# Transposing h by VectorE instead of TensorE in the support stage of a two-layer graph convolution

### What does this kernel compute?

```python
# x (2048, 512), adj (2048, 2048), weight (512, 512), bias (512), all float32
h = relu(layernorm(x))
x = x + adj @ (h @ weight) + bias            # layer 0; "support" is h @ weight
h = relu(layernorm(x))
a = (adj + adj.T) * 0.5 + eye
d = sum(a, axis=1) ** -0.5                   # 0 where the sum is not positive
x = x + (adj @ (d[:, None] * a * d[None, :])) @ h    # regrouped: adj @ (norm_adj @ h)
return x
```

### Which lines change?

From tile 4 on, x is loaded a second time in slices of 128 features, so that each partition block of 32 holds one slice of 32 rows, and VectorE's 32x32 transpose alone gives h transposed. The mean then has to stand in another layout: VectorE writes it times a mask into `mean_parts`, one small matmul per two tiles spreads it, and ScalarE copies it out of PSUM. ScalarE centres in four activations of 128 columns, one per row block. GpSimd makes `hT_lo`. VectorE adds the bias in layer 1, from `bias_rows`. The first four tiles are still transposed by TensorE; the weight rows are taken in the order that the slices give.

```diff
     x_rows = x.rearrange("(q t a) d -> q a t d", q=G, a=B)
+    x_slices = x.rearrange("(r t a) (q n) -> q a t r n", r=G, a=B, q=G)
+    w_rows = weight.rearrange("(q c b) d -> q b c d", q=G, c=ND)
     out_rows = out.rearrange("(q t a) d -> q a t d", q=G, a=B)
...
         res = sb("res", [P, NT, D])
+        EARLY = 4
         X_GROUPS = ((0, 1), (1, 2), (2, 3), (3, 4), (4, 6), (6, 8), (8, 12), (12, 16))
+        SLICE_GROUPS = ((4, 5), (5, 6), (6, 10), (10, 16))
         RSTD_GROUPS = ((0, 2), (2, 4), (4, 8), (8, 12), (12, 16))
...
             if u % H == H - 1:
                 return s_acc, NT + H + G * (u // H + 1)
             return s_unit, NT + u - u // H
+        def in_slices(v):
+            return v.rearrange("p (q c b) -> p q c b", q=G, c=ND)
+        def by_slices(v):
+            return v.rearrange("p (c q b) -> p q c b", c=ND, q=G)
         def unit(t, s):
...
             load_x(0, (0, 1))
             load_x(1, (0, 1))
-            for c in range(ND):
-                sp.dma_start(w_raw[:, c * D:(c + 1) * D], weight[c * P:(c + 1) * P, :]).then_inc(s_w[c], 16)
-            for j in range(2, len(X_GROUPS) - 1):
-                load_x(j)
+            for q in range(G):
+                sp.dma_start(w_raw[group(q), :].rearrange("b (c d) -> b c d", c=ND), w_rows[q, :, :, :]).then_inc(s_w, 16)
+            def load_slices(j):
+                t0, t1 = SLICE_GROUPS[j]
+                for q in range(G):
+                    if t1 - t0 == 1:
+                        sp.dma_start(nxt[group(q), t0, :].rearrange("a (r n) -> a r n", r=G),
+                                     x_slices[q, :, t0, :, :]).then_inc(s_xt[j], 16)
+                    else:
+                        for r in range(G):
+                            sp.dma_start(nxt[group(q), t0:t1, r * P:(r + 1) * P], x_slices[q, :, t0:t1, r, :])\
+                              .then_inc(s_xt[j], 16)
+            load_x(2)
+            load_x(3)
+            load_x(4)
+            load_slices(0)
+            load_slices(1)
+            load_x(5)
+            load_slices(2)
+            load_x(6)
             load_src(0, 0)
-            load_x(len(X_GROUPS) - 1)
+            load_slices(3)
+            load_x(7)
             sp.wait_ge(s_wlo, ND)
             load_src(1, 1)
...
                 nc.gpsimd.affine_select(out=m[:, :], in_=m[:, :], compare_op=ALU.not_equal, fill=v,
                                         base=0, pattern=[[-1, P]], channel_multiplier=1).then_inc(s_ident, 1)
-            def add_bias(t0, n):
-                for t in range(t0, t0 + n):
-                    pool.dma_start(res[:, t, :], bias.rearrange("(a n) -> a n", a=1).broadcast_to([P, D]),
-                                   accum_op=ALU.add).then_inc(s_xb[t // 4], 16)
-            for t in range(0, NT, 4):
-                pool.wait_ge(s_h, t + 4)
-                add_bias(t, 4)
+            nc.gpsimd.memset(same_all[:, :], 0.0).then_inc(s_mask, 1)
+            nc.gpsimd.memset(neg_mask[:, :], 0.0).then_inc(s_mask, 1)
+            pool.wait_ge(s_mask, 2)
+            for r in range(G):
+                nc.gpsimd.memset(neg_mask[B * r:B * (r + 1), r:r + 1], -1.0).then_inc(s_mask, 1)
+            pool.wait_ge(s_mask, 2 + G)
+            for c in range(G):
+                for q in range(G):
+                    block_of = same_all[:, B * c:B * (c + 1)]
+                    nc.gpsimd.affine_select(out=block_of, in_=block_of, compare_op=ALU.not_equal, fill=1.0, base=-B * q,
+                                            pattern=[[-1, B]], channel_multiplier=1).then_inc(s_mask, 1)
+                    pool.wait_ge(s_mask, 3 + G + G * c + q)
+            for t in range(EARLY, NT):
+                pool.wait_ge(s_hThi, t + 1)
+                nc.gpsimd.tensor_tensor(hT_lo[:, t % 2, :], nxt[:, t % 2, :], hT_hi[:, t % 2, :].bitcast(fp32),
+                                        ALU.subtract).then_inc(s_hTlo, 1)
+            pool.wait_ge(s_sup, NT)
+            pool.dma_start(bias_rows[:, :], bias.rearrange("(a n) -> a n", a=1).broadcast_to([P, D])).then_inc(s_bias, 16)
             nc.gpsimd.memset(col_sum[:, :], 0.0).then_inc(s_cinit, 1)
...
             idle_products(FILL)
             transpose_h(1, 1, False)
             first_supports()
-            support(2, 2, lambda: transpose_h(3, 1), reused=False)
-            support(3, 3, lambda: transpose_h(4, 0), reused=False)
-            with pe.Fori(1, NT // 4 - 1) as i:
-                for e in range(4):
-                    support(4 * i + e, e, lambda: transpose_h(4 * i + e + 1, (e + 1) % 2))
-            for e in range(3):
-                support(NT - 4 + e, e, lambda: transpose_h(NT - 3 + e, (e + 1) % 2))
-            support(NT - 1, 3)
+            def spread_means(t):
+                pe.wait_ge(s_mask, 2 + G + G * G)
+                pe.wait_ge(s_mean, t)
+                if t > EARLY + 2:
+                    pe.wait_ge(s_mean_kept, (t - EARLY) // 2 - 1)
+                else:
+                    pe.wait_ge(s_hTlo, t // 2)
+                nc.tensor.matmul(acc[:, HT + t // 2 % 2, 0:2 * G], same_all[:, :],
+                                 mean_parts[:, t:t + 2, :].rearrange("p t r -> p (t r)"),
+                                 start=True, stop=True).then_inc(s_mean_psum, 1)
+            def before_low(t):
+                if t == 2:
+                    transpose_h(3, 1)
+                if t % 2 == 0 and t + 2 < NT:
+                    spread_means(t + 2)
+            for t in range(2, NT):
+                support(t, t % 4, lambda: before_low(t), reused=t >= 4)
...
             def center(t):
                 act.wait_ge(s_mean, t - 1)
                 act.wait_ge(s_hT, t - 1)
-                nc.scalar.activation(nxt[:, t % 2, :], res[:, t, :], ACT.Relu, bias=neg_mean[:, t:t + 1])\
-                  .then_inc(s_h, 1)
+                nc.scalar.activation(by_slices(nxt[:, t % 2, :]), in_slices(res[:, t, :]), ACT.Relu,
+                                     bias=neg_mean[:, t:t + 1]).then_inc(s_h, 1)
+            def keep_means(t):
+                act.wait_ge(s_mean_psum, (t - EARLY) // 2 + 1)
+                nc.scalar.copy(slice_mean[:, t:t + 2, :].rearrange("p t r -> p (t r)"),
+                               acc[:, HT + t // 2 % 2, 0:2 * G]).then_inc(s_mean_kept, 1)
+            def center_slices(t):
+                for j, (t0, t1) in enumerate(SLICE_GROUPS):
+                    if t == t0:
+                        act.wait_ge(s_xt[j], 16 * G * (1 if t1 - t0 == 1 else G))
+                if t % 2 == 0:
+                    act.wait_ge(s_mean_kept, (t - EARLY) // 2 + 1)
+                for r in range(G):
+                    m = slice(r * P, (r + 1) * P)
+                    ins = nc.scalar.activation(nxt[:, t, m], nxt[:, t, m], ACT.Relu, bias=slice_mean[:, t, r:r + 1])
+                ins.then_inc(s_h, 1)
+            def split_slices(t):
+                act.wait_ge(s_hT, t + 1)
+                act.wait_ge(s_sup, t - 1)
+                nc.scalar.copy(hT_hi[:, t % 2, :], nxt[:, t % 2, :]).then_inc(s_hThi, 1)
             def split_hT(t, par):
...
             HEAD_STEPS = {11: (0, 2), 12: (2, 4), 13: (4, 6), 14: (6, HEAD_BLOCKS)}
             for u in range(2, NT):
-                if u + 1 < NT:
-                    split_hT(u + 1, (u + 1) % 2)
+                if u % 2 == 0 and u + 2 < NT:
+                    keep_means(u + 2)
+                if u == 2:
+                    split_hT(3, 1)
+                elif u + 1 < NT:
+                    split_slices(u + 1)
                 if u + 2 < NT:
-                    center(u + 2)
+                    center_slices(u + 2)
                 split_support(u - 1)
                 if u in (4, 8, 12):
...
                 m = slice(HEAD_BLOCKS * P, N)
                 split_block(t, blk_hi[:, t, m], blk_lo[:, t, m], tr[:, t, m])
+            def add_bias(t):
+                nc.vector.tensor_tensor(res[:, t, :], res[:, t, :], bias_rows[:, :], ALU.add).then_inc(s_xb, 1)
             def take_x1(t, par, n):
                 dve.wait_ge(s_acc, t + 1)
+                dve.wait_ge(s_xb, t + 1)
                 nc.vector.tensor_tensor(res[:, t, :], acc[:, par, :], res[:, t, :], ALU.add).then_inc(s_x1, 1)
                 dve.wait_ge(s_x1, t + 1)
                 tile_stats(t, n)
             def center(t):
-                nc.vector.tensor_scalar(nxt[:, t, :], res[:, t, :], mv[:, t, 0:1], 0.0, ALU.subtract, ALU.max)\
-                  .then_inc(s_h, 1)
+                nc.vector.tensor_scalar(by_slices(nxt[:, t, :]), in_slices(res[:, t, :]), mv[:, t, 0:1], 0.0,
+                                        ALU.subtract, ALU.max).then_inc(s_h, 1)
+            def part_means(t):
+                if t == EARLY:
+                    dve.wait_ge(s_mask, 2 + G)
+                nc.vector.tensor_scalar(mean_parts[:, t, :], neg_mask[:, :], mv[:, t, 0:1], None, ALU.mult)\
+                  .then_inc(s_mean, 1)
+            def transpose_slices(t):
+                dve.wait_ge(s_h, t + 1)
```

(53 more changed lines are left out.)

### Where does the old version spend its time?

One profiled execution on the slowest core, in us unless ns is written; L12 is line 12 of the kernel. 1 busy time (PEld: TensorE's weight loads), 2 busy tenths in 40 slices (PEclk: granted clock), 3 DMA queues, 4 the chain that ended last, 5 costly groups with the idle time before them and its releaser, 6 DMA issues.

```text
span 572.3 us, 9396 instructions
## 1 busy us (share of the span) xinstructions
PE 567.6 (99%) x3168; PEld 497.7 (87%) x3168; DVE 382.5 (67%) x516; ACT 286.0 (50%) x858; POOL 74.7 (13%) x75
## 2 busy tenths in 40 slices
PE   9999999999999999999999999999999999999997
PEld 7888888888888888888888888888999999999997
DVE  6888756565565456975645544489899588768762
ACT  4677796677677573442331521444744333333330
POOL 0433411113113111000000000001220111001000
PEclk9999999999999999999999999999999999999999
DMA  7996999756756558899975665658378888797811
GB/s 229 242 213 149 244 262 285 206 163 214 198 166 220 147 174 194 178 220 222 227 199 162 188 174 176 187 163 221 124 170 205 225 209 243 225 228 169 227 41 37
DMA packets 88033, 110.56 MB, mean 193 GB/s; under 512 B 7616, under 2 KB 56768, under 8 KB 85952
## 3 DMA queue, kind: packets, MB, share of 16 engines
q1 hardware_dynamic: 81056, 97.15, 61.8%
q0 software_dynamic: 6656, 12.58, 12.9%
q10 hardware_dynamic: 288, 0.39, 0.2%
HBM read 89.13 MB, written 20.97 MB: 192 GB/s over the span
## 4 chain that ended last, share of the span: by engine, by line
PE 99%; ACT 0%; DVE 0%; issue 0%
PE acc L465 30%; PE acc L467 30%; PE acc L466 30%; PE acc L484 7%; PE acc L474 1%; PE acc L503 1%; PE acc L561 1%; PE acc L596 0%; ACT hT_hi L714 0%; ACT blk_hi L756 0%; DVE res L1350 0%; DVE part L1039 0%
## 5 line engine op out<-in xcount | busy, mean ns | idle before, releaser
L465 PE MATMUL acc<-act_hi,blk_hi 128*128 128x512 f32 (+2 forms) x768 | 271.7, 354 | 0.0
L467 PE MATMUL acc<-act_hi,blk_lo 128*128 128x512 f32 (+2 forms) x768 | 271.7, 354 | 0.0
L466 PE MATMUL acc<-act_lo,blk_hi 128*128 128x512 f32 (+2 forms) x768 | 271.6, 354 | 0.0
L466 PEld LDWEIGHTS acc<-act_lo,blk_hi 128*128 128x128 f32 x768 | 145.2, 189 | 20.1
L465 PEld LDWEIGHTS acc<-act_hi,blk_hi 128*128 128x128 f32 x768 | 145.2, 189 | 20.0
L467 PEld LDWEIGHTS acc<-act_hi,blk_lo 128*128 128x128 f32 x768 | 145.2, 189 | 19.9
L1000 DVE TENSOR_TENSOR blk_lo<-tr,blk_hi 128x1024 fp32r<-128x1024 f32 (+2 forms) x80 | 115.7, 1446 | 42.2 <-ACT blk_hi L816 20.6
L733 ACT ACTIVATE blk_hi<-tr 128x128 fp32r<-128x128 f32 x256 | 75.3, 296 | 39.5 <-issue 18.7
L816 ACT CAST blk_hi<-tr 128x1024 fp32r<-128x1024 f32 x32 | 33.6, 1051 | 103.7 <-PE acc L467 85.6
L903 ACT CAST blk_hi<-tr 128x1024 fp32r<-128x1024 f32 x32 | 33.5, 1051 | 49.1 <-PE acc L467 37.0
L435 POOL TENSOR_TENSOR col_sum<-col_sum,col_part 128x16 f32<-128x16 f32 x16 | 33.0, 2061 | 121.4 <-ACT blk_hi L733 120.7
(11 more groups left out here) (113 smaller groups left out, 627.1 us busy)
## 6 DMA issues: line engine op xcount, KB each, us to landing
tr<-adj_t_blocks SPq DMA_DIRECT2D x52, 512.0 KB, 5.1
nat<-in_adj_dram SPq DMA_DIRECT2D x64, 256.0 KB, 5.7
adj_t_blocks<-tr SPq DMA_DIRECT2D x16, 1024.0 KB, 3.9
nat<-in_adj_dram SPq DMA_DIRECT2D x64, 128.0 KB, 5.3
nat<-in_adj_dram SPq DMA_DIRECT2D x128, 64.0 KB, 2.7
late<-adj_t_blocks SPq DMA_DIRECT2D x12, 512.0 KB, 6.1
res<-in_L_gnn_bias_dram POOLq DMA_DIRECT2D x16, 256.0 KB, 10.8
spare<-adj_t_blocks SPq DMA_DIRECT2D x8, 512.0 KB, 5.2
```

Of the source, the lines that this page charges most:

```text
L465: nc.tensor.matmul(dst, w[0], a[0], start=first, stop=False)
L466: nc.tensor.matmul(dst, w[0], a[1], start=False, stop=False)
L467: return nc.tensor.matmul(dst, w[1], a[0], start=False, stop=last)
```

### How long did it take before?

| | before |
|---|---|
| time, median of 3 | 573.76 us |
| the profiled execution: its own time / its span | 573.91 / 572.3 us |
| TensorE matmuls busy | 567.6 us (99%), granted clock full in each of the 40 slices |
| VectorE / ScalarE / GpSimd busy | 382.5 / 286.0 / 74.7 us |
| VectorE busy, 10 to 60 us | 42.6 of 50 us |
| the cast to hT_hi of the fifth tile starts (timeline) | 18.36 us |
| transposes on TensorE in a steady tile, start to next start | 3.21 us |
| transfers of x rows, issue to landing, median | 3.9 us |

### Faster or slower?

The edit cost 3.1% of the run time.

With the change the kernel takes 592.30 us (median of 4 runs, 592.12 to 592.59), before 573.78 us on the same chip: a ratio of 1.0312, 95% interval 1.0293 to 1.0330. That is 18.5 us or 3.1% slower; the prediction was 581.0 us, with a range of 575.5 to 586.0.

What follows compares the result with a forecast made beforehand. The prediction took the support stage to set the kernel's end, slowed by the ScalarE-VectorE loop and late x rows: 573.8 + 2.9 + 4.2 = about 581 us. It predicted 581.0 us, range 575.5 to 586.0.

Steps and rivals of the forecast that it cites:

- TensorE saves 12 x 0.36 us: Support stage from the fifth tile: dropped transposes save 4.3 us, means cost about 1; about 3 gained if TensorE stayed full, not expected.
- The loop of ScalarE and VectorE: Support stage: cast, centring, act_hi, act_lo, transpose and handoffs in turn take 3.47 us a tile against 3.21; +2.9 over eleven tiles.
- the centring: ScalarE in the support stage: the old centring of 0.62 us becomes four short activations, put at 0.85 us.
- The other terms: Per tile: cast 0.48, act_hi 0.68, act_lo 0.66 after overlap, transpose 0.70, handoffs about 0.1 us.
- The x rows of tiles 8 to 11: Issued by 23 us after 52 issues, landing near 27; tile 8's statistics delay tile 6's transpose, 4.2 us beyond the loop.
- The bias adds in layer 1: Bias adds moved to VectorE in layer 1 fall into its idle time.

### Why was the prediction right in its direction and wrong in its size?

Times of single tiles here are starts of ScalarE's cast to hT_hi, and a step is the distance of two such starts.

**The main cause.** The support stage lost its lead. TensorE, which had no pause there before, came to wait for a chain with three limits: all four weight transfers must land before the first weight cast (first cast at 9.74 instead of 6.73 us; with the old transfers put back alone, 6.20); VectorE and ScalarE wait for each other in turn, because VectorE's transpose stands behind act_lo, 3.81 us a tile where TensorE needs 2.9; and the x rows of tiles 12 to 15 land near 49 us. Of the 18.5 us by which the kernel got slower (592.30 against 573.78), putting the transpose ahead of act_lo and leaving out the second load of tiles 10 to 15 together gave back 10 (582.35 us). With the transpose ahead and no second load at all the kernel took 582.75 us, and with the old weight transfers put back on top of that 576.58, another 6. The start of `aggregate` moved with them: 76.03, 65.38, 60.43 us, 57.98 before the change.

**The forecast that TensorE saves 12 x 0.36 us and pays about 1 for the means if it stays full, and that it won't.** This was right. With the transpose ahead of act_lo and the second load of tiles 10 to 15 left out, tiles 12 to 14 came at 2.89 to 2.95 us instead of 3.21, and the saving showed; in the kernel as changed it is buried.

**The loop of ScalarE and VectorE, put at 3.47 us a tile and +2.9 us over eleven tiles.** The mechanism was right, the size was not. It measured 3.81 us, and the term that missed is the centring: four activations of 128 columns take 1.19 us from the first start to the next operation's, not 0.85. By the same sum the loop is worth 11 x (3.81 - 3.21) = 6.6 us. The other terms held within 0.06 us.

**The x rows of tiles 8 to 11, said to land near 27 us and to cost 4.2 us at tile 6.** They cost nothing in the kernel as changed, and yet they were later than forecast. They were issued up to 25.3 us, not 23: one issue lasts 0.43 us, but from start to start the early ones took 0.46 to 0.47. The statistics of tile 8, which need them, ran at 30.09 us, straight behind the transpose of tile 5, with no wait: the late start and the loop had moved them back that far. With the old weight transfers put back alone everything up to there came 3 us sooner, and the same statistics waited 2.97 us, until 30.15; tile 6 then took 5.49 us. With the transpose ahead of act_lo and the last slices left out they waited 0.8 us, until 30.16. So the wait that was forecast is real and was hidden. The rows of tiles 12 to 15 had no term in the sum, and they were the ones that cost: the 16 slice transfers ahead of them took 11.1 us to issue, 0.69 each on average (0.43 to 2.03), with the transfer engines busy throughout (a share of 1.04 to 1.25 from 25 to 50 us), and VectorE waited 3.6 us. Tile 10 then took 6.07 us, 2.3 above the loop. Leaving out those slices alone brought the step to 3.81 us.

**The start was left out of the sum.** This is the step that failed most. The diff turns four weight transfers, each with its own wait, into four that must all be there. Tile 2 came 4.5 us later (17.33 against 12.87 us). With the old weight transfers put back alone it came at 14.34 us, and with them, the transpose ahead of act_lo and no second load at 13.20, so the weight accounts for 3.0 to 4.1 of the 4.5 us; whether it is the common wait or the other layout of the transfers, the runs don't separate. Between tiles 2 and 3 another 2.0 us went (4.69 against 2.65): ScalarE's copy of the first means stands ahead of the cast of tile 3, and waits 1.9 us for a matmul, which itself waits for VectorE's statistics of tiles 4 and 5. This is read from the timeline and was not tried on its own. Neither was priced. Between tiles 3 and 4 came 1.5 us more, whose cause is open.

**The account.** Differences of the starts, after less before: up to tile 2 +4.5, to tile 4 +3.6, to tile 9 +3.0, tile 10 +2.9, tiles 11 to 15 +4.4, to `aggregate` -0.25; sum 18.05 us. In the +4.4 are two tiles of 4.4 to 4.6 us, where an operation of VectorE's inverse root, ahead of act_hi, took 1.14 and 1.16 us instead of 0.16 beside GpSimd's subtraction, and a granted TensorE clock of 0.63 to 0.69 between 50 and 60 us, whose own cost is not shown.

**GpSimd's hold on VectorE** was not foreseen and counts for little. GpSimd makes hT_lo by a 128x512 subtraction of 1.29 us, and some short operations of VectorE that start beside it last until it ends. With that subtraction halved the kernel took 590.80 us, 1.5 less by the medians, with intervals that overlap, and the two tiles behind an inverse root took 1.1 us less. The Trainium skill, "SBUF — State Buffer", section "Who interferes with whom", says that VectorE and GpSimd share one pair of ports, that an operation of VectorE competes for it when it is in a two-port mode, or when it has two SBUF inputs and the GpSimd operation reads SBUF, and that the second to issue blocks until the first ends. The trace agrees: VectorE's 128x4 multiplication of mask and mean lasted to 32.21 us behind GpSimd's end at 32.18, and to 31.94 behind 31.91 when GpSimd's was halved; the batch statistics, with one input, ran beside it in 0.65 to 0.69 us.

**The bias adds in layer 1, forecast as free.** They are: behind the first matmul of `aggregate` TensorE's only wait is one of 0.2 us, and the whole 18.0 us between the two spans is there at that matmul (76.03 against 57.98 us).

### What carries over to other kernels?

When work leaves a full engine, follow the new order of its feeders tile by tile: an operation put last in one queue and first needed by the other closes a loop, and its length is the sum of both queues' pieces, here 3.81 us with neither engine full (30 to 45 us: VectorE busy 13.1, ScalarE 10.4 of 15 us). Price every line of the diff, also those that only make room for the idea, such as weight transfers in another layout. And where several limits stand side by side, undo them together: putting the transpose ahead of act_lo gave 2.3 us alone, leaving out the second load of tiles 10 to 15 gave 2.5, and both at once 10; the old weight transfers gave 0.3 alone, which is noise, and 6 with the other limits gone. A wait that the trace doesn't show may only be hidden by another one, as that for the x rows of tile 8 was.

### What was not expected of the hardware?

Four activations of 128 columns take 1.19 us where one of 512 takes 0.62 from start to start, that is 0.30 us for each short one. SyncE's transfer issues lasted 0.43 us each in the first group of sixteen slice transfers, 0.47 from start to start; in the second group they lasted 0.43 to 2.03 us, 0.69 from start to start on average. And a VectorE operation on four columns, 0.16 us by itself, took up to 1.31 us when it started beside GpSimd's 128x512 subtraction.
